# Input norm and logits copy moved to ScalarE, token weights scaled in one VectorE operation, in a fused Mamba and mixture-of-experts kernel

### What does this kernel compute?

```python
h = _layernorm(x, axis=-1) * (1 + ca) + sa          # the input norm
x = x + ga * mamba(h, ...)                          # 2048 tokens, 256 features, 512 channels, 16 states
h = _layernorm(x, axis=-1) * (1 + cb) + sb
x = x + gb * moe(h, ...)

# in moe: 64 experts of width 64 and one shared expert
logits = x @ gate_w.T
topv, topi = jax.lax.top_k(logits, TOP_K)
rw = jax.nn.softmax(topv, axis=-1)
W = jnp.zeros((N, E)).at[jnp.arange(N)[:, None], topi].set(rw)
gu = jnp.einsum('nh,eih->nei', x, gu_w)
gate, up = (gu[..., :I], gu[..., I:])
out = jnp.einsum('nei,ehi->nh', jax.nn.silu(gate) * up * W[:, :, None], dp_w)
```

### What does the change do?

For chunks 2 and 3, VectorE computes shift = -mean * rstd at the end of `residual`, and ScalarE applies the norm as x * rstd + shift, four operations of 128x256, in slot 5 of the next phase. ScalarE copies the logits out of PSUM in the seam, in front of `outputs`. One `scalar_tensor_tensor` with a broadcast sum replaces four `tensor_scalar` for the token weights. Chunks 0 and 1 keep the VectorE norm.

```diff
 # ScalarE
+            def norm_apply(c):
+
+                sca.wait_ge(root_ready, c - 1)
+                sca.wait_ge(piece_ready, (c - 1) * ROUND + KH)
+                for t in range(TT):
+                    last = nc.scalar.activation(x_norm_in[:, t, :], x_tok[c % 3][:, t, :], ACT.Identity,
+                                                bias=shift[:, t:t + 1], scale=rstd[:, TT + t:TT + t + 1])
+                last.then_inc(xn_ready, 1)
...
                         if scan and k == 2:
                             pair_tanh(m, 0, 0)
+                    if moe and p + 1 < CH and k == 5:
+                        norm_apply(p + 1)
                     if p + 1 < CH:
                         pre_piece(p + 1, k - 1)
...
                     decay(p + 1, 0, 2, 0)
+                if scan:
+                    sca.wait_ge(logits_ready, p + 1)
+                    nc.scalar.activation(logits[:].rearrange("p t e -> p (t e)"), logits_ps[:, 0:TT * (E + 1)],
+                                         ACT.Copy).then_inc(logits_taken, 1)
                 if moe:
                     outputs(m)
 # VectorE
                 norm_root(post_step, post_sync, 0, 2 * TT if p + 2 < CH else TT)
                 norm_apply(x_norm, x, 0, xn2_ready)
+                if p + 2 < CH:
+                    v.scalar_tensor_tensor(shift[:], mean_var[:, TT:, 0], -1.0, rstd[:, TT:], ALU.mult, ALU.mult) \
+                        .then_inc(root_ready, 1)
...
                 if k == 0:
-                    dve.wait_ge(logits_ready, p + 1)
-                    post_step(v.tensor_copy(logits[:].rearrange("p t e -> p (t e)"),
-                                            logits_ps[:, 0:TT * (E + 1)]))
-                    post_sync()
+                    dve.wait_ge(logits_taken, p + 1)
...
-                    for t in range(TT):
-                        last = v.tensor_scalar(w_tok[:, t, 0:E], e_val[:, t, :], e_sum[:, t:t + 1], 0.5,
-                                               ALU.mult, ALU.mult)
-                    last.then_inc(wtok_ready, 1)
+                    v.scalar_tensor_tensor(w_tok[:, :, 0:E], e_val, 0.5, e_sum[:].to_broadcast([P, TT, E]),
+                                           ALU.mult, ALU.mult).then_inc(wtok_ready, 1)
...
                 for j in late[4:]:
                     late_pair(m, j)
-                if p + 2 < CH:
-                    dve.wait_ge(piece_ready, (p + 1) * ROUND + KH)
-                    norm_apply(x_norm_in, x_tok[(p + 2) % 3], TT, xn_ready)
```

More of the change, by code:

```diff
@@ L106, in adaln_mamba_moe @@
         rstd = sb("rstd", [P, 2 * TT])
+        shift = sb("shift", [P, TT])
         var_eps = sb("var_eps", [P, 2 * TT])
@@ L147, in adaln_mamba_moe @@
         neg_max = sb("neg_max", [P, TT])
-        e_sum = sb("e_sum", [P, TT])
+        e_sum = sb("e_sum", [P, TT, 1])
         w_tok = sb("w_tok", [P, TT, E + 2])
@@ L242, in adaln_mamba_moe @@
         dve_post = sem("dve_post")
+        root_ready = sem("root_ready")
         xn_ready = sem("xn_ready")
@@ L293, in adaln_mamba_moe @@
         logits_ready = sem("logits_ready")
+        logits_taken = sem("logits_taken")
         negmax_ready = sem("negmax_ready")
@@ L1117, in router @@
                     post_sync()
-                    post_step(v.tensor_reduce(e_sum[:], e_val, AX.X, ALU.add))
+                    post_step(v.tensor_reduce(e_sum[:, :, 0], e_val, AX.X, ALU.add))
                     post_sync()
```

### Where does the old version spend its time?

The page is one execution under the profiler, slowest core; times in us unless marked ns, Lnnn a source line. Parts: engine busy times, 40 slices in busy tenths (PEclk is TensorE's granted clock), DMA queues, the critical chain, the costliest instruction groups (busy, mean ns, idle before and its releaser), DMA issues.

```text
span 1010.9 us, 9571 instructions
## 1 busy us (share of the span) xinstructions
PE 946.8 (94%) x2408; PEld 430.2 (43%) x2414; DVE 826.4 (82%) x1161; ACT 390.4 (39%) x631; POOL 624.5 (62%) x548
## 2 busy tenths in 40 slices
PE   8879976989999999989999999899999999999997
PEld 5233323534334446433434446344444554444443
DVE  5799998999999988999999979999999654433343
ACT  2545555344444443544445343444444121111111
POOL 2388667698788893898788874999999400000000
PEclk9999999899999999999999999999999999999999
DMA  5122122354444463454435452455555424444441
GB/s 194 47 81 65 61 78 61 113 160 149 139 143 140 142 169 99 130 163 146 143 120 165 148 161 80 139 178 180 162 183 162 119 74 129 122 129 130 130 130 53
DMA packets 84363, 129.31 MB, mean 128 GB/s; under 512 B 11724, under 2 KB 32844, under 8 KB 84180
## 3 DMA queue, kind: packets, MB, share of 16 engines
q1 hardware_dynamic: 84000, 128.15, 41.6%
q10 hardware_dynamic: 308, 0.54, 0.2%
HBM read 125.75 MB, written 2.90 MB: 127 GB/s over the span
## 4 chain that ended last, share of the span: by engine, by line
PE 73%; DVE 16%; issue 6%; ACT 3%; POOL 1%; DMA 0%; DVEq 0%; ACTq 0%; SPq 0%; POOLq 0%
PE bank L1426 19%; PE bank L1404 18%; PE bank L1415 18%; DVE states L1020 6%; DVE d_bu L1005 4%; PE bank L1466 3%; PE bank L1335 3%; PE bank L1443 2%; PE bank L1375 2%; PE bank L1299 1%; DVE bank L978 1%; PE bank L1365 1%; POOL prod L503 1%; DVE act L1028 1%; DVE bank L1037 1%
## 5 line engine op out<-in xcount | busy, mean ns | idle before, releaser
L503 POOL TENSOR_TENSOR prod<-states,c_repl 128x512 f32<-128x512 f32 x256 | 331.7, 1301 | 110.5 <-DVE states L1020 110.2
L1020 DVE TENSOR_TENSOR_SCAN states<-bank,carry,d_bu 128x512 f32<-128x512 f32 x248 | 312.6, 1272 | 8.5 <-ACT bank L662 5.6
L662 ACT ACTIVATE bank<-dt,a_neg 128x512 f32<-128x512 f32 x256 | 176.0, 690 | 251.8 <-DVE states L1020 251.7
L512 POOL TENSOR_TENSOR y<-y,prod 128x512 f32<-128x512 f32 x192 | 247.4, 1288 | 21.8 <-POOL prod L503 0.4
L1404 PE MATMUL bank<-h_moe,w_gu 128*128 128x512 f32 x512 | 245.1, 601 | 13.2 <-DVE inter L1047 13.1
L1426 PE MATMUL bank<-inter,w_down 128*128 128x512 f32 (+1 forms) x528 | 248.3, 593 | 1.4 <-DVE inter L1047 1.4
L1415 PE MATMUL bank<-h_moe,w_gu 128*128 128x512 f32 x512 | 241.1, 593 | 6.4 <-DVE bank L1037 6.4
L678 ACT ACTIVATE act<-bank 128x512 f32<-128x512 f32 x132 | 78.6, 595 | 253.0 <-PE bank L1404 226.7
L1404 PEld LDWEIGHTS bank<-h_moe,w_gu 128*128 128x128 f32 x512 | 93.8, 191 | 143.9 <-issue 143.5
L1426 PEld LDWEIGHTS bank<-inter,w_down 128*128 128x128 f32 (+1 forms) x528 | 99.7, 190 | 123.7 <-issue 123.3
L1415 PEld LDWEIGHTS bank<-h_moe,w_gu 128*128 128x128 f32 x512 | 96.9, 190 | 130.3 <-issue 119.0
(11 more groups left out here) (150 smaller groups left out, 576.3 us busy)
## 6 DMA issues: line engine op xcount, KB each, us to landing
w_gu<-pair_w SPq DMA_DIRECT2D x132, 256.0 KB, 2.7
w_rep<-w_scratch SPq DMA_DIRECT2D x264, 128.0 KB, 3.2
w_down<-pair_w SPq DMA_DIRECT2D x132, 128.0 KB, 2.6
c_repl<-bc_scratch SPq DMA_DIRECT2D x64, 256.0 KB, 3.9
b_rep<-bc_scratch SPq DMA_DIRECT2D x63, 256.0 KB, 3.7
x_tok<-x_in SPq DMA_DIRECT2D x4, 512.0 KB, 3.7
out_dram<-x_mid SPq DMA_DIRECT2D x4, 512.0 KB, 2.9
w_in<-in_proj SPq DMA_DIRECT2D x1, 1024.0 KB, 6.1
```

Of the source, the lines that this page charges most:

```text
L503: nc.gpsimd.tensor_tensor(prod[:, r, e, :], states[:, hf, d, :], c_repl[:, hf, :], ALU.mult).then_inc(prod_done[hf], 1)
L512: nc.gpsimd.tensor_tensor(y[:, d, :], y[:, d, :], prod[:, r, e, :], ALU.add).then_inc(acc_done, 1)
L662: nc.scalar.activation(da_bank(p, i, c, e)[:], dt[p % 2][:, d, :], ACT.Exp, scale=a_neg[:, d, bass.ds(i * HALVES + c // 2, 1)]).then_inc(d ...
L1020: v.tensor_tensor_scan(states[:, hf, d, :], da_bank(p, i, c, e)[:], d_input[:, e, :], carry[:, d, bass.ds(i * HALVES + hf, 1)], ALU.mult, ...
```

### How fast was the old version?

| | before |
|---|---|
| time, median of 3 runs | 1014.37 us (1013.94 to 1014.7) |
| the profiled execution: its own time / its span | 1012.72 us / 1010.9 us |
| TensorE (matmul) busy | 946.8 us, 94% |
| VectorE busy | 826.4 us, 82% |
| ScalarE busy | 390.4 us, 39% |
| GpSimd busy | 624.5 us, 62% |
| chain that ended last, by engine | PE 73%, DVE 16%, ACT 3%, issue 6% |
| L885 to x_norm_in, 4 chunks: 16 operations | 8.0 us, 560 ns each on average |
| L1101, logits copy, 4 operations | 1.7 us, 418 ns each |
| L1123, weights, 16 operations | 3.4 us, 277 ns each |

### What did the forecast say?

The prediction took the chain of waits, over VectorE from 422.29 to 437, as the bound. Zero for VectorE's savings plus 2 x 1.1 = 2.2 us of delay gave 1016.6 us, range 1014.0 to 1018.2.

### Faster or slower?

| | before | after |
|---|---|---|
| time, median of 7 runs each | 1014.52 us (1013.94 to 1015.83) | 1019.81 us (1017.0 to 1021.47) |
| the profiled execution: its own time / its span | 1012.72 / 1010.9 us | 1019.81 / 1018.0 us |
| VectorE busy | 826.4 us | 820.4 us |
| ScalarE busy | 390.4 us | 395.6 us |
| mean granted TensorE clock | 0.991 | 0.983 |

A forecast was written before the change was run, and what follows sets the result against it.

The forecast's parts named there:

- The delay in slot 6, 1.1 us in each of two phases: Phases 1 and 2, slot 6: ScalarE norm delays the b_rep copy, d_bu starts 1.1 us late; 2.2 us in all.
- The forecast that it is never taken back: Behind slot 6: everything shifts, and no later stretch has slack on both VectorE and TensorE to recover the delay.
- Nothing else happens to TensorE: Behind d_bu in phases 1 and 2: everything only shifts; no term besides 2 x 1.1 us was counted.
- VectorE's savings are worth zero in all seams: About 2.6 us saved in each of two seams, 0.8 in two others, all before the gate product: counted zero.
- The forecast's 1.8 us for the four operations: Seam behind phase 1: VectorE's four norm operations take 1.8 us, part of about 2.6 us saved.
- the rival named in the forecast: Two seams: GpSimd and scans enter slot 3 earlier, first weighing 1.5 us sooner; about 1013.5 us, no chance of its own.
- The logits copy and the single weights operation cost nothing: Seams: the logits copy falls into ScalarE idle time; VectorE's 0.42 us and some 0.4 us saved count zero.

### Why was the prediction right and wrong?

The direction was right. The time (1016.6 us forecast, 1019.8 measured) was too low and lay outside the range. In what follows a phase has 32 slots, which every engine goes through in order, and behind them a seam; slot 1 and slot 5 are places early in a phase.

**Main cause.** The slowdown comes from the place of the ScalarE norm, slot 5 of phases 1 and 2, in front of a copy (b_rep to PSUM) that VectorE needs at once. With only the norm moved the kernel took 1019.09 us; with everything but the norm, 1014.96, no different from before. With the norm in slot 1 of the same queue it took 1011.81. The cost has two parts:

- Directly, the copy is late, and VectorE and with it TensorE start slot 6 later by 1.36 us, twice: 2.7 us.
- TensorE's idle time in slot 5 grows from 2.4 to 3.8 us, and its granted clock falls to the lower level behind it. With 3 us of matmuls of zeros in that idle time the direct delay stayed (1.36 us in each phase), the clock stayed at 1.00 there, and the kernel took 1014.88 us: about 4.3 us less, uncertain by 1.8. The same filling took 0.7 us from the kernel before, uncertain by 1.0, so of the 4.3 about 3.6 belong to the change.

Together 6.3 us, against the 7.5 us that lie between slot 5 and slot 1 (1.0048 against 0.9974, uncertain by some 2). What the change saves on VectorE stands against it, about 2 us in the seam behind phase 0 in the traces at full clock (2.6 by the ratio of the kernel with the norm in slot 1). That leaves about 4 us of the 4.9 measured; the sum closes no better than the uncertainty of its terms.

Point by point:

- *The delay in slot 6, 1.1 us in each of two phases.* Right in mechanism, slightly small in size. The four operations took 2.06 us, not 1.8, and the shift was 1.36 us. The forecast that it is never taken back also held: the difference stays constant over hundreds of microseconds.
- *Nothing else happens to TensorE.* This is the step that failed: the cost of the lower clock was put at nothing, and it came to some 4 us. The forecast moved every later operation by the delay and kept its duration. It read that the up matmul waited for VectorE until 434.83 with 2.44 us of idle time, and didn't ask what a longer wait does to the engine behind it. In the trace of the kernel after, four matmuls behind a wait of 3.81 us took 3.78 us; behind the 2.44 us of the kernel before they had taken 1.98. A warning was in the trace of the kernel before: early in phase 3 TensorE was idle for 3.34 us until 649.5, and its clock fell:

```profile
648.00:652.00 4.00, 2.46 (x4) 1.15 (x5) 3.82 (x5) 1.54 (x3) 3.86 (x4) 0.61 0.86 261
```

  With the other terms put right and this one left out, the forecast would have been worse: 2.7 us of delay less 2 us of saving come to about 1015 us. Leaving out the saving hid part of the clock's cost, and that is luck.
- *VectorE's savings are worth zero in all seams.* Right for the seam behind phase 1: VectorE stood idle for 1.73 us before the same gate product. Wrong for the seam behind phase 0, to which the forecast carried it over unread. In the trace of before TensorE ran there at the lower clock and was itself the chain. In traces where it kept the full clock there, the chain of waits runs over VectorE (in the two kernels with the norm in slot 1 its last 3 us lie on ScalarE, the norm among them). From the kernel with the norm back on VectorE (start us, us, what):

```profile
184.60 1.19 DVE states L1036
185.79 1.68 DVE x_norm_in L901 x3
187.48 1.23 issue
188.70 0.40 DVE x_norm_in L901
189.10 1.19 DVE states L1036
190.30 1.11 DVE d_bu L1021
```

  The forecast's 1.8 us for the four operations held for the seam behind phase 1 (1.81 us). In this one they took 3.40 us: two of them, 1.36 and 1.50 us long, each ran beside a GpSimd operation of 1.3 us and ended some 0.15 us behind it, in each of the four kernels that have them there. Whether GpSimd held them up was not tried. Without the four, at full clock, the seam was shorter by 1.6 to 1.9 us, and by another 0.1 to 0.4 with the logits copy on ScalarE and the single weights operation. With the ScalarE norm in slot 1, adding VectorE's old operations again as dead work took the time from 1011.81 to 1015.12 us, with 3.39 us for the four. So the rival named in the forecast, that the relieved VectorE pulls the chain forward and gives 1013.5 us, was half true: it does, by about 2 us, in the other seam, but that doesn't cover the delay and the clock.
- *The logits copy and the single weights operation cost nothing.* Right: with these two alone the kernel took 1014.96 us, ratio 1.0002 (0.9991 to 1.0013).

Why the clock falls in one execution and not in another stays open. Up to slot 5 of phase 1 the kernel before with the filling is the kernel before without it, and yet the windows of the seam behind phase 0 differ. The kernel before:

```profile
186.00:190.00 4.00, 2.90 (x19) 2.66 (x17) 4.00 (x6) 2.64 (x4) 2.63 (x2) 0.76 0.70 251
190.00:194.00 4.00, 4.00 (x10) 2.30 (x10) 3.93 (x15) 1.10 (x3) 2.65 (x3) 0.50 0.00 0
```

The kernel before, filled in slot 5:

```profile
186.00:190.00 4.00, 2.32 (x19) 2.09 (x20) 4.00 (x6) 2.64 (x4) 2.06 (x2) 1.00 0.96 349
190.00:194.00 4.00, 3.95 (x17) 2.20 (x18) 3.97 (x8) 0.69 (x1) 2.26 (x2) 1.00 0.00 1
```

Of the 4.3 us that the filling gave back, the traces place 2.9 in slots 7 and 8 of the two phases (1.0 and 1.9 us in the kernel after, none when filled). The other 1.4 us have no place; one trace of each kernel can't show how often the clock falls in the other seams. In this pair they are no help: the 2.3 us by which the seam behind phase 0 differs lie before the first filling, and later each trace has one fall of 1.6 to 1.7 us, in different seams.

### What carries over to other kernels?

Work moved to an engine that is mostly idle costs by what stands behind it in that engine's queue, not by its share of busy time: look for a slot in which the engine waits and the next consumer doesn't (here slot 1, 7.5 us better than slot 5). Before a change lengthens a wait of TensorE, read the granted clock behind the longest waits that are already there, and price the matmuls behind the new one at the lower clock as well. And read each seam by itself, at either clock: which engine forms the chain can hang on the clock that this one trace happened to have.

### What was not expected of the hardware?

- The granted clock fell around the end of 3.8 us of idle time in slot 5 in 4 of 4 cases (two kernels, two phases each) and of 2.4 us in 4 of 8 (four kernels, two phases each); with the idle time filled, in 0 of 4. A fall cost 0.9 to 1.9 us there. So few cases don't tell the two lengths apart by themselves. It also fell in all eight traces at 3.3 to 3.5 us of idle time early in phase 3.
- The Trainium skill (TensorE: Matmul & The Clock Gate, "Part 1: The HAM clock gate") says that the array's clock is gated to 1.2 GHz by how busy it has recently been, and that the same kernel differs in it from run to run. The traces here agree: identical instructions ran at 0.50 in one execution and at 1.00 in another.
- The ScalarE operation of 128x256 with bias and scale per partition took 585 ns, four in a row 2.06 us; the VectorE operation that it replaces took 408 ns at the median, but 1358 and 1497 ns for two of the four in the seam behind phase 0 of the kernel before, and the same within 11 ns in the three other kernels that have it there. Each ran beside a GpSimd product or sum of 1.3 us; that this held it up was not tried.
